# Encoder and up projection as three reduced-precision products of rows and weights split in two parts

## The chip, the cores and the metric

The kernel runs on one core of one Trainium2 chip. The metric is the device time of one execution in microseconds; the time before is the median of three runs. TensorE is PE in the profile's rows (PEld its weight loads), VectorE is DVE, ScalarE is ACT, GpSimd is POOL. All times below are microseconds unless ns is written.

## What is computed

A small language-model tower over 64 sequences of 256 tokens, 64 channels wide. Cut to what matters here:

```python
h = einsum(gather(emb, x + offsets -4..4), conv_W) + conv_b            # token window, 9 rows of 64
n = layernorm(h)
phase_k = tanh(tanh(n @ kw1 + kb1) @ kw2 + kb2) * pi                    # the same for q
value   = n @ vw + vb
retrieved = sum over 32 phases of causal cumsum(cos_k*value)*cos_q + sin
h = h + retrieved / sqrt(position * 32)
n = layernorm(h)
H = gelu(n @ W1 + b1)                                                   # up: 64 -> 256
probs = softmax(H @ Wg + bg);  e = argmax(probs)
out = h + probs[e] * (H @ Wd[e] + bd[e])                                # 8 experts, one picked
```

The two products that the change touches are `n @ [kw1, qw1]` (the encoder, 64 to 128 channels) and `n @ W1` (up, 64 to 256 channels).

## The kernel before, in words

The 16,384 tokens are 128 tiles of 128, in 16 groups of 8 tiles. The program is a hand-written pipeline: one iteration `i` does the token window and convolution of group `i`, the first layer norm's product and the phases of group `i - 1` ("features"), scores and retrieval of group `i - 2` ("attend"), and the feed-forward part of group `i - 3` ("ffn"). There are 19 iterations; iterations 3 to 15 hold all four stages, 0 to 2 fill the pipeline, 16 to 18 drain it. Iteration 1 (called early in the code) has its convolution ahead of the features and prepares the weights too.

Each engine runs its own instruction list in the order in which the code stands, and every hand-over is a semaphore. PSUM's eight banks are shared by a fixed table of jobs (`BANK_JOBS`): a job may start when the job before it in its bank was taken out (`wait_free`), and who needs its result waits for that bank to be full or taken (`wait_full`, `wait_taken`). Bank 4 goes up0, up2, attn_in, hidden0, phase_k; bank 3 goes retrieved_tok0, weights_ch, ffn_in, conv_tok; banks 0 and 1 hold the ten window transposes and four of the experts.

Rows are turned from token-major to channel-major by TensorE (`token_to_channel`, L939): job attn_in for the encoder, ffn_in for up, each 128 partitions (two halves of 64 channels) by 512 tokens. ScalarE copies the bank out (`copy_out`, L496) into `normed[1]` or `normed[2]`. The encoder (`encode`, L1103) is then two fp32 matmuls, one on partitions 0 to 63, one on 64 to 127, into banks 4 and 5; up (`up`, L1063) is two such pairs, one ahead of each half of the scores (L1030). The transpose back of the convolution (`conv_back`, L947) needs bank 3, so ffn_in must have been taken.

Weight preparation is done in iteration 1 on VectorE: `split_feature_weights` (L689, L690) and `split_ffn_weights` (L695 to L701), chained one behind the other. The expert products (L988) already use three products of parts: `act_hi` and `act_lo` come from VectorE (L783, L789), the down weights are split once. VectorE's list in iteration i runs: two score masks (L757), `scaled` of the first norm (L725), start positions (L655), two more masks, the four splits of `act` (L783, L789), the addition of the retrieved rows (L828), the routing chain (L841 to L863, in which ScalarE computes `exps`, L592, from `below`, L845), the picks of the experts (L739) with norm sums between, `scaled` of the second norm, and again picks. ScalarE copies windows 6 to 9 (L504) behind `exps`. GpSimd adds the picked experts (L450 to L453), writes the result (L479), takes the root of the variances (L438) and issues the gathers (L422).

## Time and profile before

| | |
|---|---|
| median of 3 runs | 603.32 us (601.74 to 603.64) |
| the profiled execution's own time | 604.6 us |
| its span | 602.5 us |
| mean granted TensorE clock | 0.977 |
| PE busy | 539.6 us (90%), 3274 matmul records |
| DVE busy | 428.0 us (71%) |
| ACT busy | 342.4 us (57%) |
| POOL busy | 383.2 us (64%) |
| one iteration in the middle | 33.4 us (up at 311.32 to up at 344.71) |

Busy shares are averages over filling, the repeated middle and draining. An fp32 matmul leaves two records, one of the reduced type (fp32r) one. A record's duration includes its way through the array, so matmuls that follow each other overlap; their distance from start to start is what one costs.

### The profile page before, as it was taken

The page shows a single profiled execution, that of the slowest core. Times are in us where ns is not written, and L with a number is a line of the kernel's source. Part 1 is how long each engine was busy: PE and PEld are TensorE (multiplying, and loading weights), DVE is VectorE, ACT ScalarE, POOL GpSimd, SP SyncE. Part 2 cuts the span into 40 slices and gives each one's busy share as a digit, 9 for nine tenths or more (in the row PEclk, how much of TensorE's full clock was granted, in tenths as well). Part 3 has the DMA queues.
Part 4 walks back from the last instruction along what each step waited for, and adds up shares of the span by engine and source line. Part 5 has one row for each costly group of instructions (what it writes and reads, how often), then busy time and mean ns, then how long its engine had stood idle before and what let it go on. Part 6 is the DMA issues. An engine that isn't in the chain of part 4 may idle for free. (4 is left out here: it accounts for less than half of the span.)

```text
span 602.5 us, 10667 instructions
## 1 busy us (share of the span) xinstructions
PE 539.6 (90%) x3274; PEld 350.1 (58%) x3274; DVE 428.0 (71%) x902; ACT 342.4 (57%) x563; POOL 383.2 (64%) x419
## 2 busy tenths in 40 slices
PE   2776889999999999999999999999999999779774
PEld 2444456666666565666666665656666565455543
DVE  4017567796969696886969696978969696866653
ACT  1446776665656566666656575656756575443140
POOL 6552527776777777776767777667767644554636
PEclk9898999999999999999999999999999999989878
DMA  5742323132322314032323224041323200000000
GB/s 153 196 133 71 86 74 105 54 97 79 96 78 72 102 23 126 26 101 73 96 78 96 78 50 124 15 116 43 96 78 96 78 20 0 18 1 18 2 17 17
DMA packets 32888, 43.42 MB, mean 72 GB/s; under 512 B 24422, under 2 KB 24678, under 8 KB 32870
## 3 DMA queue, kind: packets, MB, share of 16 engines
q0 software_dynamic: 10240, 37.76, 21.8%
q1 hardware_dynamic: 22630, 5.43, 4.4%
q8 instruction: 10, 0.16, 0.1%
q14 instruction: 8, 0.07, 0.0%
HBM read 38.98 MB, written 4.19 MB: 72 GB/s over the span
## 5 line engine op out<-in xcount | busy, mean ns | idle before, releaser
L422 POOL DMA_INDIRECT window<-in_emb,start x128 | 124.2, 970 | 39.5 <-issue 37.1
L739 DVE TENSOR_TENSOR picked<-bank,weight 128x512 f32<-128x512 f32 x128 | 85.7, 687 | 82.1 <-PE bank L988 78.7
L450 POOL TENSOR_TENSOR add<-picked 128x512 f32<-128x512 f32 x64 | 84.1, 1314 | 85.2 <-DVE picked L739 71.1
L988 PE MATMUL bank<-down_hi,act_hi 128*128 128x512 f32 x256 | 109.4, 428 | 1.6 <-DVE logits L841 1.6
L963 PE MATMUL bank<-ident,window 128*128 128x128 f32 (+1 forms) x640 | 96.1, 292 | 12.7 <-ACT window_t L504 5.6
L988 PE MATMUL bank<-down_hi,act_lo 128*128 128x512 f32 x256 | 102.7, 401 | 0.0
L988 PE MATMUL bank<-down_lo,act_hi 128*128 128x512 f32 x256 | 102.7, 401 | 0.0
L504 ACT ACTIVATE window_t<-bank 128x512 f32<-128x512 f32 (+1 forms) x156 | 86.4, 593 | 25.4 <-PE bank L963 25.1
L963 PEld LDWEIGHTS bank<-ident,window 128*128 128x128 f32 (+1 forms) x640 | 72.2, 148 | 41.5 <-ACT window_t L504 14.5
L438 POOL TENSOR_TENSOR rstd<-variance,minus_half 128x8 f32<-128x8 f32 x32 | 54.2, 1695 | 54.1 <-DVE variance L719 54.0
L973 PE MATMUL bank<-window_t,conv_wt 128*64 128x512 f32 (+1 forms) x320 | 72.2, 597 | 1.5 <-ACT window_t L504 0.8
L567 ACT ACTIVATE act<-bank,up_b 128x512 f32<-128x512 f32 x64 | 40.5, 684 | 53.2 <-PE bank L1063 53.2
L789 DVE TENSOR_TENSOR act_lo<-act,act_hi 128x512 fp32r<-128x512 f32 x64 | 61.1, 956 | 2.5 <-DVE h_all L828 2.1
L988 PEld LDWEIGHTS bank<-down_hi,act_hi 128*128 128x128 f32 x256 | 49.7, 194 | 11.8 <-DVE act_lo L789 2.3
L988 PEld LDWEIGHTS bank<-down_hi,act_lo 128*128 128x128 f32 x256 | 49.4, 193 | 11.5
L452 POOL TENSOR_TENSOR add<-add 128x256 f32<-128x256 f32 x64 | 52.6, 822 | 5.0
L988 PEld LDWEIGHTS bank<-down_lo,act_hi 128*128 128x128 f32 x256 | 49.8, 195 | 8.2
L783 DVE CAST act_hi<-act 128x512 fp32r<-128x512 f32 x64 | 50.1, 802 | 3.2 <-ACT act L567 3.2
L973 PEld LDWEIGHTS bank<-window_t,conv_wt 128*64 128x64 f32 (+1 forms) x320 | 22.1, 137 | 43.6 <-issue 42.7
L757 DVE TENSOR_TENSOR attn<-bank,mask 128x384 f32<-128x384 f32 x64 | 32.6, 550 | 10.9 <-PE bank L1030 10.9
L1063 PE MATMUL bank<-normed,up_w 64*128 64x512 f32 x128 | 36.1, 640 | 3.4 <-ACT act L567 3.3
L453 POOL TENSOR_TENSOR expert_out<-add 128x128 f32<-128x128 f32 x64 | 33.8, 528 | 5.0
(134 smaller groups left out, 816.1 us busy)
## 6 DMA issues: line engine op xcount, KB each, us to landing
out_h<-result SPq DMA_DIRECT2D x16, 256.0 KB, 2.6
window<-in_emb,start POOLq DMA_INDIRECT x128, 3.8
picked<-in_wd SPq DMA_DIRECT2D x2, 256.0 KB
picked<-in_bd SPq DMA_DIRECT2D x16, 2.0 KB
picked<-in_conv_w SPq DMA_DIRECT2D x1, 144.0 KB
conv_wt<-in_conv_w SPq DMA_DIRECT2D x1, 128.0 KB
picked<-in_w SPq DMA_DIRECT2D x2, 64.0 KB
x_rows<-in_x SPq DMA_DIRECT2D x1, 64.0 KB, 1.9
```

The costliest lines, as they stand in the source:

```text
L422: eng.indirect_dma_start(out=window[:, t, 0:WINDOW], out_offset=None, in_=emb, in_offset=bass.IndirectOffsetOnAxis(ap=start8[:, t:t + 1], ...
L438: G.tensor_tensor(rstd[s][:, :], variance[s][:, :], minus_half[:, :], ALU.pow)\
L450: chain(G.tensor_tensor(add4[:, :, :], picked[:, two, 0:4 * D], picked[:, two, 4 * D:8 * D], ALU.add))
L452: chain(G.tensor_tensor(add2[:, :, :], add4[:, :, 0:2 * D], add4[:, :, 2 * D:4 * D], ALU.add))
L504: S.activation(window_t[0:rows, k, half * HALF:(half + 1) * HALF], bank[BANK_OF[job]][0:rows, :], ACT.Copy).then_inc(free[BANK_OF[job]], 1)
L567: S.activation(act[:, part, half * HALF:(half + 1) * HALF], bank[BANK_OF[job]][:, :], ACT.Gelu, bias=up_b[:, part:part + 1]).then_inc(free ...
L739: V.tensor_tensor(picked[:, t, :].rearrange("p (e d) -> p e d", e=EXPERTS), bank[BANK_OF[job]][:, :].rearrange("p (e d) -> p e d", e=EXPERTS),
L783: V.tensor_copy(act_part(act_hi, n), act_part(act, n)).then_inc(split_hi, 1)
L789: V.tensor_tensor(act_part(act_lo, n), act_part(act, n), act_part(act_hi, n).bitcast(fp32), ALU.subtract).then_inc(split_ready, 1)
L963: last = T.transpose(bank[BANK_OF[job]][0:rows, s * P:(s + 1) * P], window[:, 4 * half + s, cols], ident[:, :])
L973: last = T.matmul(bank[b][half * D:(half + 1) * D, :], weights(k)[0:rows, :], src(k)[0:rows, half * HALF:(half + 1) * HALF], start=(k == 0 ...
L988: last = T.matmul(bank[b][:, :], a[:, k, cols], w[:, k, :], start=(k == 0 and n == 0), stop=(k == 1 and n == 2))
```

## The change

Both products are computed from parts. The weights `kq_w` and `up_w` become `kq_hi`, `kq_lo`, `up_hi`, `up_lo`, split once. ScalarE's copy of the bank now writes `normed_hi` in the reduced type and signals a new semaphore, without releasing the bank; VectorE subtracts it from the bank into `normed_lo` (a new instruction, 128 by 512, twice in an iteration) and releases the bank. TensorE adds three products into the same bank: hi by hi, weight-lo by hi, hi by rows-lo. The value weights and the scores stay fp32.

```diff
-        kq_w = sb("kq_w", [P, P])
+        kq_hi = sb("kq_hi", [P, P], fp32r)
+        kq_lo = sb("kq_lo", [P, P], fp32r)
...
-        up_w = sb("up_w", [P, HIDDEN])
+        up_hi = sb("up_hi", [P, HIDDEN], fp32r)
+        up_lo = sb("up_lo", [P, HIDDEN], fp32r)
...
-        normed = {s: sb(f"normed{s}", [P, HALF]) for s in (1, 2)}
+        normed_hi = {s: sb(f"normed_hi{s}", [P, HALF], fp32r) for s in (1, 2)}
+        normed_lo = {s: sb(f"normed_lo{s}", [P, HALF], fp32r) for s in (1, 2)}
...
+            def normed_high(eng, s, job, i):
+                wait_full(eng, job, i)
+                S.activation(normed_hi[s][:, :], bank[BANK_OF[job]][:, :], ACT.Copy).then_inc(normed_hi_ready[s], 1)
...
-                    copy_out(eng, normed[1][:, :], "attn_in", i)
+                    normed_high(eng, 1, "attn_in", i)
...
-                    copy_out(eng, normed[2][:, :], "ffn_in", i)
+                    normed_high(eng, 2, "ffn_in", i)
...
-                V.tensor_copy(kq_w[:, :], bank[7][:, 0:P]).then_inc(s_weights_ready, 1)
+                link(V.tensor_copy(kq_hi[:, :], bank[7][:, 0:P]))
+                V.tensor_tensor(kq_lo[:, :], bank[7][:, 0:P], kq_hi[:, :].bitcast(fp32), ALU.subtract)\
+                    .then_inc(s_weights_ready, 1)
...
-                V.tensor_copy(up_w[:, :], bank[7][:, P + D:P + D + HIDDEN]).then_inc(s_weights_ready, 1)
+                link(V.tensor_copy(up_hi[:, :], bank[7][:, P + D:P + D + HIDDEN]))
+                V.tensor_tensor(up_lo[:, :], bank[7][:, P + D:P + D + HIDDEN], up_hi[:, :].bitcast(fp32), ALU.subtract)\
+                    .then_inc(s_weights_ready, 1)
...
+            def normed_low(eng, s, job, i):
+                eng.wait_ge(normed_hi_ready[s], i - (LAG_FEATURES if s == 1 else LAG_ATTEND) + 1)
+                b = BANK_OF[job]
+                V.tensor_tensor(normed_lo[s][:, :], bank[b][:, :], normed_hi[s][:, :].bitcast(fp32), ALU.subtract)\
+                    .then_inc(free[b], 1)
...
                     split_ffn_weights()
                 if early(i):
+                    normed_low(eng, 1, "attn_in", i)
...
                 split_high(0, 2)
+                if features and not early(i):
+                    normed_low(eng, 1, "attn_in", i)
                 split_low(0)
...
                     norm_apply(eng, 2, i - LAG_ATTEND)
                 if not conv:
                     picks(5)
+                if attend and not conv:
+                    normed_low(eng, 2, "ffn_in", i)
+                if attend and conv:
+                    normed_low(eng, 2, "ffn_in", i)
                 if conv:
                     picks(5)
...
-                    for half in range(2):
...
-                        T.matmul(bank[b][:, :], up_w[rows, cols], normed[2][rows, :], start=True, stop=True)\
-                            .then_inc(full[b], 1)
+                    products = ((up_hi, normed_hi), (up_lo, normed_hi), (up_hi, normed_lo))
+                    for m, (w, n) in enumerate(products):
+                        for half in range(2):
...
+                            last = T.matmul(bank[b][:, :], w[rows, cols], n[2][rows, :], start=(m == 0), stop=(m == 2))
+                            if m == 2:
+                                last.then_inc(full[b], 1)
...
-                    wait_taken(eng, "attn_in", i)
+                    eng.wait_ge(normed_hi_ready[1], i - LAG_FEATURES + 1)
                     for half in range(2):
                         wait_free(eng, f"hidden{half}", i)
...
+                    products = ((kq_hi, normed_hi), (kq_lo, normed_hi), (kq_hi, normed_lo))
```

VectorE, in an iteration with all stages, from the second pair of masks to the routing chain (attn is a masked score, act the up result, logits the first step of routing). Before:

```order
L757 TENSOR_TENSOR attn<-bank,mask 128x384 [waits bank7_full]
L783 CAST act_hi<-act 128x512 [waits bank4_free] x2
L789 TENSOR_TENSOR act_lo<-act,act_hi 128x512 [waits split_hi]
L783 CAST act_hi<-act 128x512 [waits bank5_free]
L789 TENSOR_TENSOR act_lo<-act,act_hi 128x512 [waits split_hi]
```

and of the change:

```order
L777 TENSOR_TENSOR attn<-bank,mask 128x384 [waits bank7_full]
L803 CAST act_hi<-act 128x512 [waits bank4_free] x2
L747 TENSOR_TENSOR normed_lo<-bank,normed_hi 128x512 [waits normed_hi_ready1]
L809 TENSOR_TENSOR act_lo<-act,act_hi 128x512 [waits split_hi]
L803 CAST act_hi<-act 128x512 [waits bank5_free]
L809 TENSOR_TENSOR act_lo<-act,act_hi 128x512 [waits split_hi]
```

One instruction is put in ahead of the first `act_lo`; the rest keeps its order.

VectorE at the end of the iteration, behind the fourth and fifth pick. Before:

```order
L739 TENSOR_TENSOR picked<-bank,weight 128x512 [waits bank6_full]
L725 TENSOR_TENSOR scaled<-h_all,rstd 128x2x4x64 [waits rstd_ready2]
L739 TENSOR_TENSOR picked<-bank,weight 128x512 [waits bank7_full,chain_ln2]
L907 COPY carried<-minus_half 128x1 [waits bank3_free]
L709 TENSOR_REDUCE sums<-h_all 128x8
```

and of the change:

```order
L759 TENSOR_TENSOR picked<-bank,weight 128x512 [waits bank6_full]
L738 TENSOR_TENSOR scaled<-h_all,rstd 128x2x4x64 [waits rstd_ready2]
L747 TENSOR_TENSOR normed_lo<-bank,normed_hi 128x512 [waits normed_hi_ready2,chain_ln2]
L759 TENSOR_TENSOR picked<-bank,weight 128x512 [waits bank7_full]
L934 COPY carried<-minus_half 128x1 [waits bank3_free]
```

The subtraction stands ahead of the pick of expert 5 and, through bank 3, ahead of TensorE's transpose back of the convolution.

TensorE, from that transpose back (conv_ch) over the first up pair to the scores. Before:

```order
L947 MATMUL bank<-ident,conv_ch 128x128 [waits bank3_free,bank2_free]
L947 MATMUL bank<-ident,conv_ch 128x128 x3
L1063 MATMUL bank<-normed,up_w 128x512 [waits bank4_free,bank5_free,bank3_free,s_weights_ready,s_ffn_loads]
L1063 MATMUL bank<-normed,up_w 128x512
L1030 MATMUL bank<-turn_q,turn_k 128x256 [waits bank7_free,sine_ready,bank6_free]
```

and of the change:

```order
L974 MATMUL bank<-ident,conv_ch 128x128 [waits bank3_free,bank2_free]
L974 MATMUL bank<-ident,conv_ch 128x128 x3
L1092 MATMUL bank<-normed_hi,up_hi 128x512 [waits bank4_free,bank5_free,bank3_free,s_weights_ready,s_ffn_loads]
L1092 MATMUL bank<-normed_hi,up_hi 128x512
L1092 MATMUL bank<-normed_hi,up_lo 128x512 x2
L1092 MATMUL bank<-normed_lo,up_hi 128x512 x2
L1057 MATMUL bank<-turn_q,turn_k 128x256 [waits bank7_free,sine_ready,bank6_free]
```

Two fp32 matmuls became six of the reduced type, at the same place.

## Rows read from the trace of the kernel before

**Rows 1.** Stretch, its us, busy of PE, PEld, DVE, ACT, POOL; clock; DMA share; GB/s.

```profile
143.00:510.00 367.00, 357.82 (x2235) 231.77 (x2234) 292.00 (x582) 232.06 (x386) 254.47 (x265) 1.00 0.26 72
```

**Rows 2.** Timeline of TensorE: start, duration, line, [idle before <-releaser].

```profile
308.02 0.60 PE L947 MATMUL bank<-ident,conv_ch 128*128 128x128 f32 x4
...
311.32 1.13 PE L1063 MATMUL bank<-normed,up_w 64*128 64x512 f32 x4
312.28 0.82 PE L1030 MATMUL bank<-turn_q,turn_k 64*128 64x256 f32 x8
...
326.05 0.39 PE L988 MATMUL bank<-down_lo,act_hi 128*128 128x512 f32 x1
326.28 0.40 PE L988 MATMUL bank<-down_hi,act_lo 128*128 128x512 f32 x1
326.69 1.15 PE L963 MATMUL bank<-ident,window 128*128 128x128 f32 x8
```

**Rows 3.** Timeline of VectorE in the same iteration.

```profile
313.13 1.02 DVE L757 TENSOR_TENSOR attn<-bank,mask 128x384 f32<-128x384 f32 x2 [0.17 <-PE bank L1030]
314.17 0.69 DVE L725 TENSOR_TENSOR scaled<-h_all,rstd 128x512 f32<-128x512 f32 x1
...
318.09 1.76 DVE L789 TENSOR_TENSOR act_lo<-act,act_hi 128x512 fp32r<-128x512 f32 x1
...
325.64 0.22 DVE L845 TENSOR_TENSOR below<-logits,top 128x64 f32<-128x64 f32 x1
```

**Rows 4.** Timeline of ScalarE: iteration 3, then the iteration of rows 2.

```profile
91.19 0.26 ACT L592 ACTIVATE exps<-below 128x64 f32<-128x64 f32 x1
...
306.83 0.60 ACT L496 ACTIVATE normed<-bank 128x512 f32<-128x512 f32 x1
...
325.90 0.26 ACT L592 ACTIVATE exps<-below 128x64 f32<-128x64 f32 x1 [1.32 <-DVE below L845]
326.06 1.06 ACT L504 ACTIVATE window_t<-bank 128x512 f32<-128x512 f32 x2
```

**Rows 5.** Timeline of GpSimd in the same iteration.

```profile
312.31 1.67 POOL L438 TENSOR_TENSOR rstd<-variance,minus_half 128x8 f32<-128x8 f32 x1 [2.64 <-DVE variance L719]
...
317.85 1.46 POOL L450 TENSOR_TENSOR add<-picked 128x512 f32<-128x512 f32 x1
```

**Rows 6.** Durations by line in ns, min/median/max: L739, L789 and weight loads of L988.

```profile
L739 DVE TENSOR_TENSOR picked<-bank,weight x128: 674/691/693, 93.7 to 594.8; 128x512 f32<-128x512 f32 x128
...
L789 DVE TENSOR_TENSOR act_lo<-act,act_hi x64: 678/693/1764, 84.6 to 580.1; 128x512 fp32r<-128x512 f32 x64
...
L988 PEld LDWEIGHTS bank<-down_lo,act_hi x256: 187/189/334, 91.9 to 593.9; 128*128 128x128 f32 x128
```

**Rows 7.** Timeline of VectorE while the pipeline fills (iterations 1 and 2).

```profile
45.50 0.42 DVE L695 COPY up_w<-bank 128x256 f32<-128x256 f32 x1
...
49.02 0.68 DVE L709 TENSOR_REDUCE sums<-h_all 128x8 f32<-128x512 f32 x1
...
52.73 0.75 DVE L895 SCALAR_TENSOR_TENSOR folded_k<-turn_k,fold 128x512 f32<-128x512 f32 x1
...
54.05 1.28 DVE L797 COPY window_t<-bank 128x512 f32<-128x512 f32 x2
```

**Rows 8.** Timeline of ScalarE in the same stretch.

```profile
48.59 1.26 ACT L544 ACTIVATE hidden<-bank,hidden_b 128x512 f32<-128x512 f32 x2
...
51.27 0.67 ACT L605 ACTIVATE turn_k<-bank,phase_k_b 128x512 f32<-128x512 f32 x1
```

**Rows 9.** Timeline of TensorE while the pipeline fills and drains.

```profile
46.93 1.13 PE L1103 MATMUL bank<-normed,kq_w 64*128 64x512 f32 x4 [0.34 <-ACT normed L496]
...
54.80 4.36 PE L963 MATMUL bank<-ident,window 128*128 128x128 f32 x20 [2.58 <-DVE window_t L797]
...
77.01 0.63 PE L947 MATMUL bank<-ident,conv_ch 128*128 128x128 f32 x4 [1.74 <-ACT normed L496]
...
575.22 1.13 PE L1063 MATMUL bank<-normed,up_w 64*128 64x512 f32 x4 [1.55 <-ACT act L567]
```

More of the change, by code:

```diff
@@ L244, in build @@
         rstd_ready = {s: sem(f"rstd_ready{s}") for s in (1, 2)}
+        normed_hi_ready = {s: sem(f"normed_hi_ready{s}") for s in (1, 2)}
         encode_begun = sem("encode_begun")
@@ L267, in build @@
         chain_setup = sem("chain_setup")
-        LN_STEPS, SOFT_STEPS, ADD_STEPS, SETUP_STEPS = 6, 7, 8, 8
+        LN_STEPS, SOFT_STEPS, ADD_STEPS, SETUP_STEPS = 6, 7, 8, 10
         ZEROED, CONSTS_EARLY, CONSTS, FEATURE_LOADS, FFN_LOADS = 5, 6, 8, 23, 23
@@ L1059, in up @@
                     cols = slice(part * P, (part + 1) * P)
-                    for half in range(2):
-                        rows = slice(half * D, (half + 1) * D)
-                        b = BANK_OF[f"up{2 * part + half}"]
-                        T.matmul(bank[b][:, :], up_w[rows, cols], normed[2][rows, :], start=True, stop=True)\
-                            .then_inc(full[b], 1)
+                    products = ((up_hi, normed_hi), (up_lo, normed_hi), (up_hi, normed_lo))
+                    for m, (w, n) in enumerate(products):
+                        for half in range(2):
+                            rows = slice(half * D, (half + 1) * D)
+                            b = BANK_OF[f"up{2 * part + half}"]
+                            last = T.matmul(bank[b][:, :], w[rows, cols], n[2][rows, :], start=(m == 0), stop=(m == 2))
+                            if m == 2:
+                                last.then_inc(full[b], 1)
                 def convolve():
@@ L1099, in encode @@
                     eng.sem_inc(encode_begun, 1)
-                    for half in range(2):
-                        rows = slice(half * D, (half + 1) * D)
-                        b = BANK_OF[f"hidden{half}"]
-                        T.matmul(bank[b][:, :], kq_w[rows, :], normed[1][rows, :], start=True, stop=True)\
-                            .then_inc(full[b], 1)
+                    products = ((kq_hi, normed_hi), (kq_lo, normed_hi), (kq_hi, normed_lo))
+                    for m, (w, n) in enumerate(products):
+                        if m == 2:
+                            wait_taken(eng, "attn_in", i)
+                            eng.sem_inc(encode_begun, 1)
+                        for half in range(2):
+                            rows = slice(half * D, (half + 1) * D)
+                            b = BANK_OF[f"hidden{half}"]
+                            last = T.matmul(bank[b][:, :], w[rows, :], n[1][rows, :], start=(m == 0), stop=(m == 2))
+                            if m == 2:
+                                last.then_inc(full[b], 1)
                 def retrieved_back():
```

## The prediction, made before the changed kernel was run

> **What bounds the kernel now.** I read busy time by stretch first [rows 1]: in the repeated middle TensorE is busy 357.8 of 367 us at a granted clock of 1.00 (2.4 GHz), VectorE 292.0. So TensorE sets the pace, and a shorter product should be worth its length. Whether it is depends on the waits, so next comes TensorE's timeline [rows 2], of one iteration; all of the middle repeat it every 33.4 us. The reader should look at one place. The last product of expert 0 starts at 326.28. Such products follow each other by 0.23 (326.05 to 326.28), so the windows behind it could start at 326.51; they start at 326.69, 0.18 late. They need bank 0, out of which ScalarE copies window 6. That copy is the first half of the pair at 326.06, done about 326.6, behind `exps`, which sat idle 1.32 waiting for VectorE's `below` [rows 4]. And `below` ends a run of VectorE work that begins with the masks at 313.13 [rows 3]. So TensorE, busy as it looks, is paced here by VectorE. The chain is: first up pair, first scores, masks, `scaled`, splits, routing, `exps`, window copy, windows 8 and 9. Only 0.18 us of an iteration is TensorE waiting there, but whatever TensorE saves between the masks and 326.51 turns into more of this wait.
>
> **The pair of products.** Before, the first up pair starts at 311.32 and the scores at 312.28: 0.96 us [rows 2]. After, six reduced products stand there. If the two row halves run side by side, as the two fp32 halves do (two of them in 0.96), the pair costs three steps of 0.23 = 0.69, and up to 0.1 for the change of type ahead of the scores. I take 0.75, a saving of 0.21. If the halves don't run side by side, it is six steps, 1.38, a loss of 0.42. I take the first: the arrangement of rows and banks is that of the fp32 pair. There are three such pairs an iteration (two up, one encoder), so TensorE's own work falls by 0.63.
>
> A rule of the Trainium skill speaks against the change: "TensorE: Matmul & The Clock Gate", Part 3, says that a weight load overlaps a running matmul only when its row group differs. By that rule the second and third products of each half would show their loads.
>
> What the trace shows is loads of 189 ns (median) in a stream of one matmul each 0.23 us on the same 128 rows [rows 6, 2], so they are hidden. If they were not, two loads of 0.19 would be added: 0.69 + 0.38 = 1.07, a loss of 0.11 a pair. That is a rival below.
>
> **VectorE's first subtraction** (`normed_lo` of the encoder). It reads a bank and an SBUF tile, 128 by 512, as the picks do: 0.69 each, 674 to 693 ns in all 128 [rows 6]. It goes in ahead of the `act_lo` that starts at 318.09. Does it move `below` by 0.69? The row of that `act_lo` answers: it took 1.76 where its median is 0.69 [rows 3, 6], and it ends at 319.85, half a microsecond after GpSimd's addition (317.85 plus 1.46 = 319.31) [rows 5]. It stood still while GpSimd worked. The picks, which read a bank, never stretch, though GpSimd is busy for 254.5 of the 367 us [rows 1]. So the new instruction should run at 318.09 to 318.78 beside GpSimd, `act_lo` then starts 0.69 later, still has to wait for 319.31, and ends at 319.85 as before. I cost it at zero. Its cover is 319.31 - 318.78 = 0.5 us of that standstill; without it the full 0.69 goes to `below`, `exps` and the windows. The rows it reads come from ScalarE's copy, which ends well before 318, so it has no wait. What is queued behind it on VectorE is the whole chain; TensorE's encoder waits for it too, but has the retrieval, the gate and the retrieved rows ahead of it.
>
> **Gain of the loop.** Of the 0.63, only the first up pair is ahead of VectorE's chain. It brings the scores, and so the masks, 0.2 earlier, but `scaled` also needs GpSimd's root, 312.31 + 1.67 = 313.98 [rows 5], and started at 314.17 [rows 3]. So it comes at most to about 314.02, and the chain moves by 0.15. The savings of the other two pairs, 0.42, end in the wait for window 6, which grows from 0.18 to about 0.66. Gain: 0.15 an iteration.
>
> **VectorE's second subtraction** (rows for up). TensorE's transpose back at 308.02 had no wait [rows 2]; bank 3 was released by the copy that ended at 306.83 + 0.60 = 307.43 [rows 4]. Now the release is the subtraction's: VectorE is idle, starts at once, 307.47 + 0.69 = 308.16. With the first load behind a wait, about 0.1, the transpose starts near 308.27, 0.25 late. Bounds: 0.14 (no load) and 0.4. The experts 6 and 7 and the next up stand behind it, so this is paid in full. The pick of expert 5 behind it on VectorE starts at 308.3 in any case (its expert ends then). Ends: 0.25 - 0.15 = +0.10 an iteration.
>
> Iterations 3 to 15 have all stages. In the first of them `exps` waited for nothing [rows 4], so there TensorE keeps its 0.63: -0.63 + 0.25 = -0.4. For the other twelve, 12 x 0.10 = +1.2. Sum +0.8.
>
> **Filling.** In iteration 1 the encoder started at 46.93, after ScalarE's copy alone [rows 9]. Now the subtraction comes behind all weight splitting, whose end is where the sums start, 49.02 [rows 7], plus the two new weight subtractions: 0.42 for up (as the copy of the same size) and some 0.35 for the encoder (a smaller one with a wait): 49.8, plus 0.69 = 50.5. The encoder ends near 51.4, and ScalarE's `hidden` goes from 48.59 to 51.45, +2.9 [rows 8]. `turn_k` goes from 51.27 + 0.67 = 51.94 to 54.8. VectorE took it up only at 52.73, so 0.8 is absorbed: `folded_k` +2.1, the window copies at 54.05 +2.1, and with them TensorE's windows at 54.80, which waited 2.58 for those copies [rows 7, 9]. I find nothing behind that absorbs it: +2.1. In iteration 2 the transpose back at 77.01 already waited 1.74 for ScalarE's copy of the rows [rows 9]; now 0.73 more for the subtraction and its start, less 0.24 from the shorter encoder ahead: +0.5. Filling costs +2.6; the savings of the encoder pair elsewhere in it are inside these figures.
>
> **Draining.** No transpose back there. The last three iterations hold five up pairs with something behind them that waits: the second up waits for the gelu of the first (575.22, 1.55) [rows 9], and the gelu and the routing follow. About 0.2 in iteration 16, 0.4 in 17 and 0.5 in 18: -1.1. The subtraction for up stands behind pick 5, ahead of a wait for pick 6, and costs nothing.
>
> **Sum.** +0.8 + 2.6 - 1.1 = +2.3 us. The profiled execution took 604.6, so it would take 606.9. It lies 1.3 above the median of 603.32, whose runs spread by 1.9; on that median I predict **605.6**.
>
> **Rivals.**
> - The subtraction isn't hidden: VectorE's chain gets the whole 0.69 in twelve iterations and one of draining. For it: the chain has no idle time from 314 to 325.9. Against: the 1.76. 13 x 0.69 = +9.0: 614.6. Chance 0.14.
> - Faster: the window copy isn't what paces. If the 0.18 at 326.69 is only a change of kind of matmul and the copy can follow earlier, every iteration keeps 0.63 and loses 0.25: 13 x -0.38 = -4.9, with +2.6 and -1.1 gives -3.4: 599.9. It decides if `below` comes 0.4 earlier than I say. Against: `exps` waited 1.3 for `below` [rows 4], and so in eleven of the thirteen iterations. Chance 0.13.
> - Loads not hidden, 1.07 a pair: TensorE's work grows by 0.33, of which 0.18 are more than the wait at 326.69 took, so that place comes 0.15 later, with 0.25: 13 x 0.40 = +5.2, filling 2.8, draining +0.5: +8.5, 611.8. Chance 0.05.
>
> For the last, the page named above is the source of the mechanism.
>
> - Row halves of the reduced type one behind the other, 1.38 a pair: 3 x 0.42 - 0.18 + 0.25 = 1.33 an iteration, 17.3 in all, filling 3.9, draining +2.1: +23, 626.6. Nothing shows it. Chance 0.04.
>
> On the first rival, the Trainium skill's page "SBUF — State Buffer", Who interferes with whom, says that a VectorE instruction with two SBUF inputs contends with a GpSimd one that reads SBUF, and one with at most one SBUF input doesn't. By it that rival costs nothing at all; no run here has yet tried this very instruction.
>
> **How the numbers follow.** The forecast has 0.64. Its own range is 603.4 to 608: the bounds of the 0.25 (0.14 to 0.4 in fourteen places, -1.5 and +2.1) and a spread of the runs of one. For 8 in 10 I add the first rival and the load rival at the top and part of the faster one below: 600.8 to 615. A measurement tells about 0.3% (1.8 us) from no change, so "same" is 601.5 to 605.1. Slower gets the three slow rivals, 0.23, and 0.35 of the forecast: 0.58. Faster: 0.13 and a little of the forecast's edge, 0.14. Same: 0.28.
>
> **What would show it.** The change does what it says if up and encoder show six reduced matmuls a pair with starts 0.23 apart by pairs, the scores 0.7 to 0.8 after the first. The subtraction is 0.69, and the first `act_lo` behind it is near 1.1 rather than 1.76. TensorE waits about 0.66 for window 6 ahead of windows 8 and 9 and 0.25 ahead of the transpose back. The middle iteration is 33.5, and iteration 3's first up starts near 80.2 rather than 77.57. An iteration of 33.0 would say that the window copy did not pace; one of 34.2, that the subtraction was not hidden.

## The result, and the profile after

The changed kernel takes **610.88 us** (median of 4 runs, 610.79 to 611.11) where the kernel before takes 603.21 (4 runs, 601.74 to 603.64): ratio 1.0132, 95% interval 1.0115 to 1.015. It is slower by about 1.3%. The profiled execution took 610.79 with a span of 608.7, that of before 604.6 with a span of 602.5, so the two traces together account for 6.2 us; the medians lie 7.7 apart.

Where the 6.2 lie is read from the start of the first up pair in each iteration:

| piece | before | after | difference | predicted |
|---|---|---|---|---|
| first up of iteration 3 (filling) | 77.57 | 82.38 | +4.8 | +2.6 |
| iteration 3 | 33.58 | 34.39 | +0.8 | -0.4 |
| iterations 4 to 15, in all | 400.25 | 404.70 | +4.45 | +1.2 |
| of these 5 to 14, each | 33.40 | 33.80 | +0.40 | +0.10 |
| from iteration 16 to the end | 91.1 | 87.2 | -3.9 | -1.1 |

The sign came out as predicted everywhere but in iteration 3. The sizes did not: filling is off by 2.2, iteration 3 has the wrong sign, and iterations 4 to 15 and draining are over three times what was predicted. The miss in draining pays for part of the others.

By stretch, answering to [rows 1] (same columns): TensorE is about as busy as before, 358.8 of 373 us, although each of its three pairs has become shorter. VectorE has its two new instructions an iteration.

```profile
147.00:520.00 373.00, 358.76 (x2309) 239.48 (x2309) 300.90 (x606) 234.38 (x387) 257.51 (x267) 1.00 0.26 72
```

TensorE's timeline of one middle iteration, answering to [rows 2]:

```profile
319.14 0.50 PE L1092 MATMUL bank<-normed_hi,up_hi 64*128 64x512 f32 x2
319.48 0.40 PE L1092 MATMUL bank<-normed_hi,up_lo 64*128 64x512 f32 x2
319.71 0.40 PE L1092 MATMUL bank<-normed_lo,up_hi 64*128 64x512 f32 x2
319.93 0.83 PE L1057 MATMUL bank<-turn_q,turn_k 64*128 64x256 f32 x8
...
333.61 0.40 PE L1015 MATMUL bank<-down_hi,act_lo 128*128 128x512 f32 x1
334.53 1.15 PE L990 MATMUL bank<-ident,window 128*128 128x128 f32 x8 [0.52 <-ACT window_t L513]
...
349.04 0.40 PE L1015 MATMUL bank<-down_hi,act_lo 128*128 128x512 f32 x1
349.62 0.63 PE L974 MATMUL bank<-ident,conv_ch 128*128 128x128 f32 x4 [0.18 <-DVE normed_lo L747]
```

The reader is to see three things. The row halves run side by side: the six products start in pairs at 319.14, 319.48 and 319.71, and the scores follow at 319.93. The pair costs 0.79 instead of 0.96. Windows 8 and 9 wait for window 6's copy: their start is 15.39 after the first up (334.53 - 319.14), and before it was 15.37 (326.69 - 311.32). The row gives 0.52 of idle time. Counted as the prediction counts it, from the last product of expert 0 plus 0.23, they are 334.53 - 333.84 = 0.69 late, where it was 0.18. The 0.51 that this grew by is all that the three pairs save, 0.17 each. And the transpose back starts 0.58 after the last product, where 0.23 is the distance without a wait: 0.35 late.

The same iteration on VectorE, answering to [rows 3], with the second subtraction at the end:

```profile
320.78 1.02 DVE L777 TENSOR_TENSOR attn<-bank,mask 128x384 f32<-128x384 f32 x2
321.98 0.69 DVE L738 TENSOR_TENSOR scaled<-h_all,rstd 128x512 f32<-128x512 f32 x1 [0.18 <-POOL rstd L442]
...
325.91 0.68 DVE L747 TENSOR_TENSOR normed_lo<-bank,normed_hi 128x512 fp32r<-128x512 f32 x1
326.51 1.17 DVE L809 TENSOR_TENSOR act_lo<-act,act_hi 128x512 fp32r<-128x512 f32 x1
...
333.47 0.22 DVE L868 TENSOR_TENSOR below<-logits,top 128x64 f32<-128x64 f32 x1
...
348.78 0.69 DVE L747 TENSOR_TENSOR normed_lo<-bank,normed_hi 128x512 fp32r<-128x512 f32 x1 [3.99 <-ACT normed_hi L505]
```

The first subtraction is hidden: it takes 0.68, the `act_lo` behind it 1.17 where it was 1.76, and together they end at 327.68 - 319.14 = 8.54 after the first up, where before it was 8.53. But `scaled`, too, stands where it was: 2.84 after the first up, 2.85 before, although the masks come 0.17 earlier. It waits for GpSimd's root, which is the next row. ScalarE stands behind `below`, idle for 1.82 where it was 1.32 [rows 4]:

```profile
320.14 1.67 POOL L442 TENSOR_TENSOR rstd<-variance,minus_half 128x8 f32<-128x8 f32 x1 [3.05 <-DVE variance L732]
```

```profile
333.73 0.26 ACT L601 ACTIVATE exps<-below 128x64 f32<-128x64 f32 x1 [1.82 <-DVE below L868]
333.89 1.07 ACT L513 ACTIVATE window_t<-bank 128x512 f32<-128x512 f32 x2
...
348.08 0.60 ACT L505 ACTIVATE normed_hi<-bank 128x512 fp32r<-128x512 f32 x1
```

While the pipeline fills, TensorE's encoder pair in iteration 1 and the phases and windows behind it, answering to [rows 9]:

```profile
50.77 0.79 PE L1138 MATMUL bank<-normed_hi,kq_hi 64*128 64x512 f32 x2 [3.67 <-DVE normed_lo L747]
51.33 0.66 PE L1138 MATMUL bank<-normed_hi,kq_lo 64*128 64x512 f32 x2
51.76 0.66 PE L1138 MATMUL bank<-normed_lo,kq_hi 64*128 64x512 f32 x2
...
53.94 1.08 PE L1224 MATMUL bank<-hidden,phase_k_w 64*64 64x512 f32 x1 [1.52 <-ACT hidden L553]
...
58.76 1.25 PE L990 MATMUL bank<-ident,window 128*128 128x128 f32 x8 [0.94 <-DVE window_t L817]
```

Its granted clock by stretches (columns as in [rows 1]); the second fence is the kernel before in the same stretches:

```profile
50.00:55.00 5.00, 2.71 (x14) 1.22 (x14) 2.85 (x7) 1.78 (x3) 0.00 (x0) 0.50 0.04 18
70.00:75.00 5.00, 3.47 (x18) 0.84 (x16) 3.67 (x11) 2.64 (x5) 1.97 (x2) 0.68 0.47 146
80.00:85.00 5.00, 3.33 (x18) 2.57 (x18) 2.46 (x6) 2.84 (x6) 0.93 (x1) 0.70 0.49 159
```

```profile
50.00:55.00 5.00, 2.32 (x18) 1.30 (x19) 4.13 (x9) 4.24 (x6) 1.78 (x1) 1.00 0.01 6
70.00:75.00 5.00, 5.00 (x27) 1.73 (x24) 2.88 (x7) 4.67 (x6) 3.89 (x4) 1.00 0.09 11
80.00:85.00 5.00, 4.90 (x40) 3.06 (x38) 4.13 (x12) 4.27 (x8) 1.67 (x1) 1.00 0.01 3
```

The encoder starts at 50.77, behind a wait of 3.67, and then runs at 1.2 GHz: a granted clock of 0.50 from 50 to 55, and products 0.43 apart where they are 0.23 apart in the middle. The phase products behind it take 1.08 each, where the first took 0.61 in the trace before. Windows come at 58.76 instead of 54.80. From 45 to 86 the granted clock is 0.79 in the mean, where it was 0.96.

In draining, the rows of the transposes of the second norm in iteration 16 and the expert products behind them, first of the changed kernel, then of the kernel before:

```profile
547.51 0.66 PE L966 MATMUL bank<-ident,scaled 128*128 128x128 f32 x4 [3.03 <-DVE scaled L738]
...
548.24 0.39 PE L1015 MATMUL bank<-down_lo,act_hi 128*128 128x512 f32 x1
548.47 0.40 PE L1015 MATMUL bank<-down_hi,act_lo 128*128 128x512 f32 x1
...
552.24 0.50 PE L1092 MATMUL bank<-normed_hi,up_hi 64*128 64x512 f32 x2
```

```profile
537.60 1.12 PE L939 MATMUL bank<-ident,scaled 128*128 128x128 f32 x4 [3.90 <-DVE scaled L725]
...
538.94 0.63 PE L988 MATMUL bank<-down_lo,act_hi 128*128 128x512 f32 x1
539.37 0.63 PE L988 MATMUL bank<-down_hi,act_lo 128*128 128x512 f32 x1
...
545.10 1.13 PE L1063 MATMUL bank<-normed,up_w 64*128 64x512 f32 x4
```

Before, the products that follow a wait of 3.90 are 0.43 apart, at 1.2 GHz; after, behind a wait of 3.03, they are 0.23 apart. From the transposes to the next up pair it was 545.10 - 537.60 = 7.50 and is now 552.24 - 547.51 = 4.73. These 2.8 are nearly all of iteration 16's -2.9. The change has no instruction in that stretch of TensorE's list, so it didn't make anything there cheaper; the clock did. The changed kernel has a stretch of half clock in iteration 16 too, with products 0.43 apart from 536.06 on, but ahead of the transposes, where it only shortened the wait for VectorE: 3.03 instead of 3.90.

### The profile page after: what moved, and what is told of

It reads as the page before. It is cut to its first block and busy times, and to the rows that moved or that the text cites. A ratio compares the mean times of both kernels' runs of the same rounds, so it can differ in the third digit from the quotient of the medians.

```text
span 608.7 us, 10898 instructions
## 1 busy us (share of the span) xinstructions
PE 538.9 (89%) x3370; PEld 358.7 (59%) x3370; DVE 442.6 (73%) x936; ACT 344.0 (57%) x563; POOL 385.9 (63%) x419
## 5 line engine op out<-in xcount | busy, mean ns | idle before, releaser
L426 POOL DMA_INDIRECT window<-in_emb,start x128 | 128.6, 1005 | 39.5 <-issue 37.1
L747 DVE TENSOR_TENSOR normed_lo<-bank,normed_hi 128x512 fp32r<-128x512 f32 x32 | 21.9, 685 | 56.0 <-ACT normed_hi L505 56.0
L809 DVE TENSOR_TENSOR act_lo<-act,act_hi 128x512 fp32r<-128x512 f32 x64 | 53.5, 837 | 2.5 <-DVE h_all L851 2.1
```

Source lines behind the costliest of these rows:

```text
L426: eng.indirect_dma_start(out=window[:, t, 0:WINDOW], out_offset=None, in_=emb, in_offset=bass.IndirectOffsetOnAxis(ap=start8[:, t:t + 1], ...
L809: V.tensor_tensor(act_part(act_lo, n), act_part(act, n), act_part(act_hi, n).bitcast(fp32), ALU.subtract).then_inc(split_ready, 1)
```

## The experiments

The theory after the first look had four parts. The middle is paced by a loop through VectorE, ScalarE and TensorE, so shorter products are worth nothing; the head of that loop is GpSimd's root; the second subtraction costs what the transpose back is late; filling costs as much as the subtraction is queued behind the weight splitting. The rivals are named with each run. Every median stands beside runs of the kernel before on the same chip: 603.19 (9 runs) for e1 to e4, 602.77 (19 runs) for e5 to e8, 603.65 (25 runs) for e9 to e12.

**One half alone.** `e4_encoder_alone` splits only the encoder, `e5_up_alone` only up. The other product stays as before; as diffs against the changed kernel:

```diff
-                    products = ((up_hi, normed_hi), (up_lo, normed_hi), (up_hi, normed_lo))
+                        T.matmul(bank[b][:, :], up_w[rows, cols], normed2[rows, :], start=True, stop=True)\
+                            .then_inc(full[b], 1)
```

```diff
-                    products = ((kq_hi, normed_hi), (kq_lo, normed_hi), (kq_hi, normed_lo))
+                        T.matmul(bank[b][:, :], kq_w[rows, :], normed1[rows, :], start=True, stop=True)\
+                            .then_inc(full[b], 1)
```

> Only the encoder is split in parts, up stays fp32 with ScalarE's plain copy. Theory: the first subtraction is hidden behind GpSimd and the encoder's saving is swallowed by window 6, so the middle iteration is 33.4 as before, and only the filling costs, 3 to 4.5 us: about 607. Rival (the first subtraction does cost VectorE's chain): the iteration is 33.6 or more and the time above 609.

> Only up is split in parts, the encoder stays fp32 with ScalarE's plain copy. Theory: no late encoder in filling; the wait at the transpose back costs 0.37 in thirteen iterations, 4.8, and draining gives back about 1: 607. Rival (the wait there is absorbed and the filling is the whole loss): 603 to 604.

Encoder alone: 607.34, ratio 1.0087 (1.0058 to 1.0116); middle iteration 33.41, first up of iteration 3 at 81.20. Up alone: 608.89, ratio 1.0083 (1.0042 to 1.0125); middle 33.77, first up at 78.25. So the encoder's part costs nothing in the middle (33.40 before) and most of what is lost in filling; up's part costs 0.37 of the middle's 0.40, and little in filling. Neither half gains anything. Encoder alone took the expected 607; up alone took 1.9 more than expected, since iteration 3 grew with it, to 34.06.

**The encoder's subtraction ahead of half of the weight splitting** (`e1_fill_order`):

```diff
+                    if c == 0 and between is not None:
+                        between()
...
-                    split_ffn_weights()
+                    split_ffn_weights(lambda: normed_low(eng, 1, "attn_in", i))
                 if early(i):
-                    normed_low(eng, 1, "attn_in", i)
```

> The changed kernel, but in iteration 1 the encoder's subtraction stands behind the first pair of down-weight splits, not behind all of them. Theory (the filling cost is the encoder's late start plus what half clock adds behind the idle time): the encoder starts near 48.6 instead of 50.77, the first up near 79 to 80 instead of 82.38, and the time falls by 2 to 4 us, to about 607.5. Rival (the loss is TensorE's added products or VectorE's added work in every iteration): the time stays within 1 us of 610.9.

609.53, ratio 1.0113 (1.0084 to 1.0141). The encoder starts at 47.91, 2.9 earlier, yet still behind a wait (1.72) and still with its products 0.43 apart. The first up of iteration 3 comes at 80.35, 2.0 earlier, and iteration 3 is 33.73. I had expected 79 to 80 and a time of about 607.5, so the gain fell short: the clock from 45 to 86 is still 0.83 in the mean, and iteration 16 lasted 32.36 instead of 30.77 and gave 1.6 back. The queue place is shown as a cause of the loss in filling; the half clock there isn't cured by it.

**Window 6 copied ahead of exps**, in the changed kernel (`e2_window6_first`) and in the kernel before (`e7_before_window6_first`), the same two lines in both:

```diff
+                later_windows(6)
                 if ffn:
...
                     S.activation(exps[:, :, :], below[:, :, :], ACT.Exp).then_inc(exps_ready, 1)
-                later_windows(6, 7, 8, 9)
+                later_windows(7, 8, 9)
```

> The changed kernel, but ScalarE copies window 6 ahead of exps. Theory (that copy behind exps paces the loop and swallows what the shorter products save): the wait of 0.52 ahead of windows 8 goes, the middle iteration falls from 33.80 to about 33.3, eleven of them, 605.4. Rival (it is no pacing wait, or the routing chain is late next): the iteration stays at 33.8 and the time at 611.

> The kernel before, with window 6 copied ahead of exps. Theory: only 0.18 an iteration was waited there, so 11 x 0.18 = 2.0: about 601.2, much less than the same edit gives on the changed kernel (5.5). Rival (the edit helps by something else, equally in both): as much as there.

In the changed kernel: 605.61, ratio 1.0063 (1.0034 to 1.0091), middle 33.30 instead of 33.80. In the kernel before: 599.58, ratio 0.995 (0.9919 to 0.9981), middle 33.11 instead of 33.40. ScalarE's timeline of the changed kernel with the edit:

```profile
327.60 0.60 ACT L513 ACTIVATE window_t<-bank 128x512 f32<-128x512 f32 x1 [0.26 <-PE bank L991]
329.17 0.26 ACT L602 ACTIVATE exps<-below 128x64 f32<-128x64 f32 x1 [0.96 <-DVE below L869]
329.33 1.18 ACT L513 ACTIVATE window_t<-bank 128x512 f32<-128x512 f32 x2
```

and TensorE's, behind a first up at 314.58:

```profile
329.05 0.39 PE L1016 MATMUL bank<-down_hi,act_lo 128*128 128x512 f32 x1
329.28 1.35 PE L991 MATMUL bank<-ident,window 128*128 128x128 f32 x8
330.38 0.47 PE L1016 MATMUL bank<-down_hi,act_hi 128*128 128x512 f32 x1
```

The copy at 327.60 fits into the time in which ScalarE was idle for `below`. Windows 8 and 9 now start right behind the last product, and 0.69 earlier after the first up than in the changed kernel (14.70 instead of 15.39). Of that, 0.19 goes into the next wait: window 9 needs the bank of window 7, whose copy is still behind `exps`, and expert 1 starts 1.10 behind the windows instead of 0.91. So the edit is worth 0.50 an iteration in the changed kernel. In the kernel before it is worth 0.29: the 0.17 by which windows 8 and 9 come earlier, and 0.12 because expert 1 starts 0.79 behind them. I had expected only the first part there, and 601.2. Both runs show the theory's loop. Of the 0.51 that the reduced products had put into the wait, the edit gives back 0.21 more than it gives the kernel before; the rest ends mostly at window 7's copy. Even so the changed kernel stays above the kernel before with the same edit, by the two ratios 1.1%.

**What heads the loop** (`e12_root_earlier`): the variance of the first norm ahead of the pick of expert 6, so that the root can start earlier.

```diff
+                if conv and not early(i):
+                    norm_variance(eng, 1, i, ln)
                 picks(6)
-                if conv and not early(i):
-                    norm_variance(eng, 1, i, ln)
                 picks(7)
```

> The changed kernel with the variance of the first norm computed ahead of the pick of expert 6, so that GpSimd's root starts about 0.65 earlier. Theory: scaled waits for the root and not for the masks, so it starts 0.12 to 0.2 earlier, below and the window copy with it, and the middle iteration falls from 33.80 to about 33.65, the time to about 609. Rival: the masks hold scaled, or the pick of expert 6 comes too late for a bank, and the middle stays at 33.80 or grows.

Its iteration begins with the up pair at 317.16. GpSimd, VectorE and TensorE in it:

```profile
317.47 1.67 POOL L442 TENSOR_TENSOR rstd<-variance,minus_half 128x8 f32<-128x8 f32 x1 [2.37 <-DVE variance L732]
```

```profile
318.80 1.02 DVE L777 TENSOR_TENSOR attn<-bank,mask 128x384 f32<-128x384 f32 x2
319.74 0.68 DVE L738 TENSOR_TENSOR scaled<-h_all,rstd 128x512 f32<-128x512 f32 x1
...
331.21 0.23 DVE L868 TENSOR_TENSOR below<-logits,top 128x64 f32<-128x64 f32 x1
```

```profile
317.16 0.50 PE L1092 MATMUL bank<-normed_hi,up_hi 64*128 64x512 f32 x2
...
332.26 1.15 PE L990 MATMUL bank<-ident,window 128*128 128x128 f32 x8 [0.24 <-ACT window_t L513]
```

The masks stand where they stood in the changed kernel (1.64 after the first up), the root starts 0.69 earlier (0.31 instead of 1.00), `scaled` 0.26 earlier (2.58 instead of 2.84) and now without a wait, `below` 0.28 earlier, and windows 8 and 9 0.29 earlier. The middle iteration is 33.51 instead of 33.80. One moved instruction gave at every step down the chain what the shorter up pair ahead of it had not, and more than the 0.12 to 0.2 expected. The median is 609.36, ratio 1.0113 (1.0056 to 1.017). Iterations 3 to 15 gained 3.5, of which 0.64 in iteration 3, which ran at full clock here; iteration 16 gave 1.6 back, at 32.34 instead of 30.77.

**More work for the first subtraction** (`e6_subtract_twice`): it is done a second time into a scratch tile, ahead of itself.

```diff
+                if s == 1 and not early(i):
+                    V.tensor_tensor(scratch[:, :], bank[b][:, :], normed_hi[s][:, :].bitcast(fp32), ALU.subtract)
                 V.tensor_tensor(normed_lo[s][:, :], bank[b][:, :], normed_hi[s][:, :].bitcast(fp32), ALU.subtract)\
```

> The changed kernel with the encoder's subtraction done twice in every iteration but the first (once into a tile that nobody reads). Theory (a subtraction beside GpSimd's addition is free up to some 0.5 us): one more of 0.6 crosses the end of that addition, so the splits behind it and the window copy come at least 0.2 later, up to a whole 0.6: 613 to 619. Rival (VectorE's chain does not pace): 611.

VectorE there, behind a first up at 320.99 (answering to the 1.17 above):

```profile
327.76 0.68 DVE L749 TENSOR_TENSOR scratch<-bank,normed_hi 128x512 fp32r<-128x512 f32 x1
328.36 0.67 DVE L750 TENSOR_TENSOR normed_lo<-bank,normed_hi 128x512 fp32r<-128x512 f32 x1
328.95 0.68 DVE L812 TENSOR_TENSOR act_lo<-act,act_hi 128x512 fp32r<-128x512 f32 x1
```

613.14, ratio 1.0151 (1.011 to 1.0192); middle 33.90, 0.10 more for 0.6 more work. `act_lo` shrinks from 1.17 to 0.68, so the second dose is nearly covered too, and then the cover is used up: 0.49 of it hidden, 0.1 not. I had expected at least 0.2 of it to show. The time lies within the expected 613 to 619 only because filling, too, became 1.0 longer (first up of iteration 3 at 83.37).

**The wait at the transpose back.** First the transposes of the second norm were put between the convolution's third and fourth block (`e3_transpose_inside`), with ScalarE's copy for up ahead of that of the convolution:

```diff
                                         start=(k == 0), stop=(k == len(k_rows) - 1))
+                    if k == 2 and between is not None:
+                        between()
```

> The changed kernel, but TensorE turns the rows for up (ffn_in) inside the convolution, after three of its five steps, and ScalarE copies them ahead of the convolution's result, so that the subtraction is over before the transpose back. Theory: the wait of 0.18 there and the 0.17 hidden in it go, the middle iteration falls from 33.80 to about 33.45, thirteen of them, 606.3. Rival (the loss of an iteration is elsewhere, as in the products themselves): above 609.5.

```profile
340.96 2.79 PE L1000 MATMUL bank<-window_t,conv_wt 128*64 128x512 f32 x12
343.69 0.65 PE L966 MATMUL bank<-ident,scaled 128*128 128x128 f32 x4
344.27 1.94 PE L1000 MATMUL bank<-window_t,conv_wt 128*64 128x512 f32 x8
346.14 0.50 PE L1017 MATMUL bank<-down_hi,act_hi 128*128 128x512 f32 x1
...
347.41 0.39 PE L1017 MATMUL bank<-down_hi,act_lo 128*128 128x512 f32 x1
347.64 0.60 PE L974 MATMUL bank<-ident,conv_ch 128*128 128x128 f32 x4
```

The wait is gone: 347.64 is 0.23 behind the last product. But nothing is won: middle 33.78, 611.22, ratio 1.0149 (1.0121 to 1.0178). From the convolution's start to the transpose back it is 6.68, as in the changed kernel (349.62 - 342.94), and 6.33 in the timeline before. Cutting the convolution in two costs 0.35, as much as the wait. My expectation of 606.3 fell, and this left open whether the wait was the cost at all.

So next the convolution was left whole (`e9_whole_convolution`): expert 4 goes behind the transposes, and VectorE subtracts ahead of its pick. VectorE also adds the down bias (`base`) ahead of the edges.

```diff
-                experts(3, 4)
+                experts(3)
                 if not early(i):
                     convolve()
...
                     token_to_channel(2, "ffn_in", i - LAG_ATTEND, i)
+                if conv and not early(i):
+                    experts(4)
                 experts(5)
```

> The changed kernel with expert 4 moved behind the transposes of the second norm on TensorE, so that the convolution starts 1.4 us earlier and is not cut in two; VectorE subtracts the rows for up ahead of the picks of experts 4 and 5, and adds the base ahead of the edges. Theory: the wait at the transpose back (about 0.35 an iteration) is gone and nothing takes its place, since the convolution stays whole: the middle iteration falls from 33.80 to about 33.45 and the time to about 606. Rival: it is the change of shape between matmuls and transposes that costs, or the convolution now waits for bank 2 (base), and the middle stays at 33.6 or more, over 608.

606.2, ratio 1.0043 (1.0022 to 1.0063); middle 33.41. The wait is gone, the convolution is one piece (338.00, 4.51), and the whole 0.39 with it. Windows 8 and 9 still start 15.39 after the first up, so the gain lies behind them, where the edit is. It came out as expected, and shows that the late transpose back was the middle's loss.

**All together.** `e8_all_three` has e1, e2 and e3 in one kernel. `e10_whole_and_windows67` has e1, e9, and both windows 6 and 7 ahead of exps; `e11_before_windows67` is the kernel before with that last edit.

```diff
+                later_windows(6, 7)
                 if ffn:
...
-                later_windows(6, 7, 8, 9)
+                later_windows(8, 9)
```

> The changed kernel with the three edits together: subtraction early in filling, window 6 ahead of exps, rows for up turned inside the convolution. Theory: TensorE keeps what its products save. Per iteration 33.39 - 0.18 - 0.17 x 3 = about 32.75; 12 x -0.64 = -7.7, filling +1 to +2, draining -1: 595 to 597. Rival (another wait is late next, the chain from conv_tok over the root to the masks or the retrieved rows): 599 to 603.

> The same with the copies of windows 6 and 7 ahead of exps and with the encoder's subtraction ahead of the second half of the weight splitting. Theory: both places where the changed kernel lost time are gone, the wait for window 6 (0.5) and for the transpose back (0.35), and TensorE keeps what the three pairs save: middle iteration 32.8 to 33.0, time 595 to 599, under the kernel before. Rival: a later copy behind exps, or VectorE's chain by way of total and the weights, takes the place: middle 33.2 or more, about 602.

> The kernel before with the copies of windows 6 and 7 ahead of exps, as the partner of the run before. With window 6 alone it had a middle iteration of 33.11. If expert 1's late start behind window 7 is what was left there, the middle falls to about 33.0 and the time to about 598 to 599; if nothing was left, 33.1 and 599.6. The difference between this kernel and the run before is what the reduced products are worth once neither waits for the copies: theory 0.1 to 0.2 an iteration less for the reduced ones.

e8: 602.54, ratio 0.999 (0.9967 to 1.0013), middle 33.27: the time of the kernel before and not the 595 to 597 that the theory gave. It keeps two costs seen above: the convolution cut in two, and the wait for window 7's copy. e10: 601.36, ratio 0.9967 (0.9943 to 0.9991), middle 33.25. e11: 600.71, ratio 0.9958 (0.9935 to 0.9981), middle 33.10. With window 7 as well the kernel before is where it was with window 6 alone (33.11). And e10 is 0.15 an iteration slower than e11, where I had expected it 0.1 to 0.2 faster; their two ratios can't be told apart. For e10 the rival's figures came out (33.2 or more, about 602), but by another wait than it named. TensorE's timeline of e10 shows it:

```profile
335.21 4.51 PE L1006 MATMUL bank<-window_t,conv_wt 128*64 128x512 f32 x20 [0.54 <-DVE base L910]
```

The convolution, now early, waits 0.54 for bank 2, out of which VectorE's `base` takes the down bias. Taken off the 33.25, that wait would leave 32.7. A kernel without it wasn't tried. Of the versions that ran, none with the reduced products beats the kernel before with one line moved (e7, 599.58).

## Why the prediction came out as it did

I predicted 605.6 and slower; 610.88 was measured. That is inside the wide range of 600.8 to 615, but outside the forecast's own range of 603.4 to 608, and the wide one reached so far up only for two rivals that did not happen. The direction was right, and so were the places of the loss but for iteration 3; that the number fell inside is in part luck, for the clock gave 2.8 back in draining that nobody had counted on. The sum was short by 3.9 us of span: +2.2 in filling, +1.2 in iteration 3, +3.3 in iterations 4 to 15, -2.8 in draining. Its own range isn't the plain sum of its bounds either, which gives 603.1 to 608.7, and `exps` waited in twelve of the thirteen iterations, not in eleven; neither changes the forecast.

- **The pair**: 0.75 predicted, 0.79 measured, halves side by side, loads hidden (0.18 to 0.19 each, pairs 0.23 apart). So a pair saves 0.17 and the three 0.51, not 0.63. The load rival would have had 1.07. By the rule in the Trainium skill's "TensorE: Matmul & The Clock Gate", Part 3, the second and third loads, of the same row group as the running matmul, would show; the trace disagrees, and the 0.79 decides.
- **The first subtraction**: cost zero, as argued from the 1.76 of `act_lo` [rows 3]. The trace and e6 bear it out: `below` is 14.33 after the first up, 14.32 before. The rule of the Trainium skill's "SBUF — State Buffer", Who interferes with whom (one SBUF input, no contention with GpSimd) agrees with the 0.68 that the instruction took beside GpSimd's addition of 325.67 to 327.13.
- **Gain of the loop, 0.15**: this step failed. I let the earlier masks bring `scaled` to 314.02, just behind the root's end at 313.98 [rows 5]. But before, `scaled` already stood at 314.17 because of the root, not of the masks: the handover from GpSimd takes 0.17 to 0.18, not 0.04, as the wait of 0.18 in the trace after says. In the trace before, the masks hid this, as they ended at about the same time. The gain was zero, and e12 shows the root as the head. Twelve iterations: +1.8.
- **The wait for window 6**: foreseen as the place where savings vanish; 0.66 predicted, 0.69 measured in the same way of counting. It is 0.18 + 0.51: with the gain of zero, all three pairs end there, and windows 8 and 9 stand at 15.39 after the first up, as before.
- **The second subtraction**: foreseen, mis-sized. 0.25 predicted inside bounds of 0.14 to 0.4; 0.35 measured. The steps are 348.08 + 0.60 = 348.68 for ScalarE's copy, 0.10 to VectorE's start, 0.69 for the subtraction, 0.15 to the transpose at 349.62. I had 0.04 and 0.10 for the two handovers; that is the difference, twelve times 0.1 or +1.2. e9 gives the price by removing it: 0.39 an iteration. The two steps together are 3.0 of the 3.3; the rest is a few hundredths an iteration that I have no single row for.
- **Iteration 3**: this step failed. I had it keep 0.63 because `exps` didn't wait there before [rows 4]. It was 34.39. Two things are in it. The iteration began at half clock (0.66 on average from 82 to 87, 1.00 before); in e1, whose clock was 1.00 there, it was 33.73. And of the 0.63 (0.51 by the measured pair) only 0.22 reached `exps` and the window copy behind it (13.40 and 13.78 after the first up in e1, 13.62 and 14.00 before): ScalarE began `exps` right behind its own window copies, which had their pace from elsewhere. 33.58 - 0.22 + 0.35 = 33.71 is within 0.02 of e1's.
- **Filling**: the step named the right queue and the right time for the encoder (50.5 predicted, 50.77 measured). What failed is that I went on at full clock from there. A wait of 3.67 now stood ahead of the encoder, and TensorE ran at 1.2 GHz behind it, and again for a part of 70 to 75 and of 80 to 85, where it had 1.00 before. At the windows the delay is 58.76 - 54.80 = 3.96 where I had 2.1. Of the excess 0.3 is the encoder's start, and most of the rest arises between 50.77 and 58.76 in products that took up to twice their time. That the clock is the missing 2.2 is read from these rows; no run filled the pipeline with the late encoder at full clock. e1 takes 2.0 of the loss of 4.8 away.
- **Draining**: the savings of about 1.1 were argued from waits on the gelu; the trace has -3.9. Of these 2.8 are the clock behind the transposes of iteration 16, which the sum had put at nothing. Without them it is -1.1, as predicted: -0.16 up to those transposes (26.04 after the first up instead of 26.20) and -0.94 behind iteration 16.

What the rivals' tests would have seen: a middle of 33.0 if the window copy did not pace (it was 33.80, and e2 shows that it paces), 34.2 if the subtraction was not hidden.

The length of iteration 16 follows from where the half clock falls in it. Counted from the transposes of the second norm, the kernel before, e4, e5 and e11 have 5.0 to 5.9 us of it, and it is 7.03 to 7.50 to the next up pair; e1, e2, e3, e7, e8, e10 and e12 have 3.1 to 3.4 us of it and 6.18 to 6.32; the changed kernel, e6 and e9 have it only ahead of the transposes, and 4.72 to 4.73. What stays open is why it falls where it does. The wait ahead of those transposes doesn't say it: it was 3.90 in the kernel before with 5.9 us of half clock behind it, 3.91 in e12 with 3.4, and 3.34 in e5 with 5.5. Up to 3 us of any two of these kernels' difference can lie there.

## What to carry to other kernels

An engine that is 97% busy can still be paced by another: look for the one place in the loop where it starts a fraction late, follow that wait back to its head, and price the edit there first, since here three shorter pairs of products on the busy engine gave nothing, one variance moved ahead of a pick gave 0.29 an iteration, and one copy moved ahead of an idle wait gave 0.5. Where two producers end close together, add each one's own handover (0.17 to 0.18 from GpSimd here) before saying which of them holds the consumer, for only making that one earlier pays. A subtraction between a bank and its release cost nothing here where the engine would have stood still for GpSimd anyway. Where the next engine comes soon after the release, it cost its length and two handovers, 0.94 from the copy's end, less the 0.59 by which the bank had been free too early: 0.35.

## What the runs showed of the hardware

- Two half-height row groups of the reduced type run side by side as the fp32 ones do; three products cost 0.34 + 0.23 + 0.22 = 0.79 where one fp32 product cost 0.96. The first of a kind after another kind costs about 0.1 more.
- Cutting a run of ten fp32 matmuls on 128 by 64 weights (20 records) in two with four transposes cost 0.35: the piece from the convolution's start to the transpose back is 6.68 instead of 6.33. I had it at zero.
- TensorE's granted clock was 0.50 behind idle stretches of 3.67 (filling) and 3.90 (draining), and 1.00 behind one of 3.03; products stood 0.43 apart instead of 0.23. It isn't one rule of the wait: e1's encoder had 0.50 behind a wait of 1.72, and in e12 a wait of 3.91 was followed by four transposes at full speed, and the clock fell to 0.50 only behind them, from 545 to 548.
- VectorE's fp32 split with both inputs in SBUF took 1.76, 1.17 or 0.68 according to how much of GpSimd's addition was left when it began (1.22, 0.62, 0.03), while a subtraction with one input in PSUM took 0.67 to 0.69 in the same place.
